# State-space kernel: skip term by ScalarE, a third turned set, three state pairs added by GpSimd, a new order within a pair

### What does this kernel compute?

```python
gate = sigmoid(x @ W2 + b2)
u = sigmoid(causal_depthwise_conv(x @ W1 + b1, conv_w, conv_b))
xp = u @ x_proj_w
delta = softplus(xp[..., :64] @ dt_proj_w + dt_proj_b)
Bm, Cm = xp[..., 64:80], xp[..., 80:]
dA = exp(delta[..., None] * A)
dBu = delta[..., None] * Bm[:, :, None, :] * u[..., None]
h_t = dA_t * h_{t-1} + dBu_t                 # for each channel and state
y_t = einsum('bdn,bn->bd', h_t, C_t) + u * D_skip
x = layernorm(x + y * gate @ Wo + bo)
x = layernorm(x + local_attention_and_ffn(x))   # two layers, not touched
```

### What does the change do?

The skip term is written to pY by ScalarE (a scaled copy of u) instead of a matmul, except in the first pair; the summing of a half waits for it. Set 3 is turned too, which makes six turned units a pair instead of four, with eight more product activations; the buffers for the third product come from laying two constants over state buffers. In units 3, 5 and 15 GpSimd adds the two weighted states, and TensorE sums one tile instead of two. The order in which the side work stands between the units is new on all four engines.

```diff
+        maskf = hb[1][:, 0, 0:256].rearrange("p (j k) -> p j k", j=2)
+        cwb = hb[0][:].rearrange("p k (c j) -> p (k c) j", j=4)
         csb = msb("csb", [128, NG, 2, T])
-        TURNED_SETS = [5, 7]
+        TURNED_SETS = [3, 5, 7]
+        ADDED = [3, 5, 15]
         TURNED = {NG * h + g: (j, h) for j, g in enumerate(TURNED_SETS) for h in range(NH)}
         SPREAD = [q for q in range(NQ) if q not in TURNED]
...
@@ -533,19 +535,19 @@
 
             def skip_rows(n, h):
 
-                if below(n, 1):
-                    pe.wait_ge(b1_done, 1)
-                else:
-                    pe.wait_ge(yg_done, NH * n + h - 1)
+                pe.wait_ge(b1_done, 1)
                 nc.tensor.matmul(pY[:, h, :], diagD[:, h, :], u[:, h, :, :].rearrange("p s t -> p (s t)"),
                                  start=True, stop=False, skip_group_check=True).then_inc(y_init, 1)
 
             def sum_states(n, q):
 
                 pe.wait_ge(hc_done, NQ * n + q + 1)
-                for k in range(2):
+                if q % NG == 0 and not below(n, 1):
+                    pe.wait_ge(y_init, NH * n + q // NG + 1)
+                states = 1 if q in ADDED else 2
+                for k in range(states):
                     mm = nc.tensor.matmul(pY[:, q // NG, :], ident[:], hb[HB[q]][:, k, :], start=False,
-                                          stop=(q % NG == NG - 1 and k == 1), skip_group_check=True)
+                                          stop=(q % NG == NG - 1 and k == states - 1), skip_group_check=True)
                 mm.then_inc(ysum, 1)
 
             def variance_rows(n):
@@ -554,57 +556,58 @@
 
             def step(i, first, last):
                 for q in range(NQ):
-                    if q == 0:
+                    if q == 0 and not last:
                         if not first:
                             pe.wait_ge(gate_e, i)
-                        turn_du(i, 0)
-                    if q == 1 and not last:
                         transposes(i + 1)
-                    if q == 10 and not first:
-                        if not last:
-                            pe.wait_ge(sig_e, i + 2)
-                        out_rows(i - 1)
+                    if q == 1:
+                        turn_du(i, 1)
                     if q == 15 and not last:
-                        pe.wait_ge(sp_a, i + 2)
-                        bT_rows(i + 1)
+                        pe.wait_ge(gate_e, i + 1)
+                        turn_du(i + 1, 0)
                     if q < NQ - 1:
                         b_rows(i, q + 1)
                     elif not last:
                         b_rows(i + 1, 0)
-                    if q == 2 and not last:
+                    if q == 1 and not last:
+                        u_rows(i + 1, 0)
                         u_rows(i + 1, 1)
                     if q == 3 and not last:
                         u_rows(i + 1, 2)
-                    if q == 10 and not last:
+                    if q == 8 and not last:
+                        pe.wait_ge(sig_e, i + 2)
                         xp_rows(i + 1)
-                    if q == 11 and not last:
-                        pe.wait_ge(bc_f_done, i + 2)
+                    if q == 9 and not last:
                         if not first:
                             pe.wait_ge(sq, i)
+                        pe.wait_ge(bc_f_done, i + 2)
                         dt_rows(i + 1)
-                    if q == 13 and not first:
+                    if q == 11 and not first:
                         if not last:
                             pe.wait_ge(sp_a, i + 2)
                         variance_rows(i - 1)
-                    if q == 15:
+                    if q == 12 and not last:
+                        pe.wait_ge(sp_a, i + 2)
+                        bT_rows(i + 1)
+                    if q == 13:
+                        if not last:
+                            pe.wait_ge(bT_copied, i + 2)
                         if not first:
                             pe.wait_ge(x_done, i)
-                        if not last:
-                            pe.wait_ge(bT_copied, i + 2)
                         gate_rows(i)
                     if q >= 2:
                         sum_states(i, q - 2)
                     elif not first:
                         sum_states(i - 1, NQ + q - 2)
-                    if q == 1:
+                    if q == 1 and first:
+                        skip_rows(i, 0)
+                        skip_rows(i, 1)
+                    if q == 5 and not last:
+                        u_rows(i + 1, 3)
+                    if q == 7 and not first:
                         if not last:
-                            u_rows(i + 1, 0)
-                        skip_rows(i, 0)
-                        turn_du(i, 1)
-                    if q == 6 and not last:
-                        u_rows(i + 1, 3)
-                    if q == 8:
-                        skip_rows(i, 1)
+                            pe.wait_ge(sig_e, i + 2)
+                        out_rows(i - 1)
 
 
             transposes(0)
@@ -628,6 +631,7 @@
             b_rows(0, 0)
             pe.wait_ge(sp_a, 1)
             bT_rows(0)
+            turn_du(0, 0)
             pe.wait_ge(bT_copied, 1)
             pairs(pe, step)
 
@@ -953,6 +957,13 @@
                                                   scale=bT[:, b, 2 * g + k:2 * g + k + 1])
                 mm.then_inc(prod_made, 1)
 
+            def skip_scaled(n, h):
+
+                act.wait_ge(yg_done, NH * n + h - 1)
+                act.wait_ge(u_sig, n + 1)
+                nc.scalar.activation(pY[:, h, :], u[:, h, :, :].rearrange("p s t -> p (s t)"), ACT.Identity,
+                                     scale=dsk[:, h:h + 1]).then_inc(y_init, 1)
+
             def square(n):
                 act.wait_ge(wo_ps, n + 1)
...
@@ -968,35 +979,62 @@
 
             def step(i, first, last):
                 for q in range(NQ):
-                    if q == 0 and not last:
+                    if q == 0:
+                        duT_copy(i, 0)
+                    if q == 1 and not last:
                         x_copy(i + 1)
+                    if q == 1:
+                        decay(i, 4)
+                        duT_copy(i, 1)
+                        products(i, 0)
+                    if q == 2 and not first:
+                        skip_scaled(i, 0)
+                    if q == 2:
+                        decay(i, 5)
                     if q == 3:
                         products(i, 1)
+                        decay(i, 6)
+                    if q == 4:
+                        decay(i, 7)
+                    if q == 4 and not first:
+                        skip_scaled(i, 1)
+                    if q == 5:
+                        products(i, 2)
+                        decay(i, 8)
+                    if q == 6:
+                        decay(i, 9)
+                    if q == 7 and not last:
+                        u_sigmoid(i + 1, False)
+                    if q == 7:
+                        decay(i, 10)
+                    if q == 7 and not first:
+                        square(i - 1)
                     if q == 8 and not last:
-                        u_sigmoid(i + 1, False)
+                        xp_copy(i + 1, False)
+                    if q == 8:
+                        decay(i, 11)
+                    if q == 9:
+                        decay(i, 12)
                     if q == 10:
-                        if not first:
-                            square(i - 1)
-                        if not last:
-                            xp_copy(i + 1, False)
-                    if q == 12 and not last:
+                        decay(i, 13)
+                    if q == 11 and not last:
                         softplus(i + 1, False)
-                    ahead = q + NDA - 1
-                    if ahead < NQ:
-                        decay(i, ahead)
-                    elif not last:
-                        decay(i + 1, ahead - NQ)
-                    if q == 0:
-                        duT_copy(i, 0)
-                        duT_copy(i, 1)
-                    if q == 1:
-                        products(i, 0)
-                    if q == 12 and not first:
+                    if q == 11 and not first:
                         rsqrt(i - 1)
+                    if q == 11:
+                        decay(i, 14)
+                    if q == 12:
+                        decay(i, 15)
                     if q == 13 and not last:
                         bT_copy(i + 1)
+                        decay(i + 1, 0)
+                    if q == 14 and not last:
+                        decay(i + 1, 1)
                     if q == 14:
                         gates(i, first)
+                    if q == 15 and not last:
+                        decay(i + 1, 2)
+                        decay(i + 1, 3)
 
             x_copy(0)
             act.wait_ge(weights, LOADED)
...
@@ -1006,7 +1044,7 @@
```

(44 more changed lines are left out.)

### What did one profiled run look like?

The page is one execution under the profiler, slowest core; times in us unless marked ns, Lnnn a source line. Parts: engine busy times, 40 slices in busy tenths (PEclk is TensorE's granted clock), DMA queues, the critical chain, the costliest instruction groups (busy, mean ns, idle before and its releaser), DMA issues. The chain is left out here.

```text
span 1251.4 us, 23091 instructions
## 1 busy us (share of the span) xinstructions
PE 1155.0 (92%) x8090; PEld 629.9 (50%) x8090; DVE 953.4 (76%) x998; ACT 871.4 (70%) x2086; POOL 924.3 (74%) x483
## 2 busy tenths in 40 slices
PE   5899999999999986789999998898799999998895
PEld 2444444454444432456666665433456666665442
DVE  3899999999999994778887785244877888775255
ACT  2767777787877752488888888432588888888443
POOL 1688979788887972799999997000899999996601
PEclk8799999999999998899999999999999999999998
DMA  6321404122130401310110100000111011000002
GB/s 186 131 94 51 144 0 144 52 91 85 59 132 3 135 1 37 65 27 17 25 25 23 25 13 19 9 0 1 28 25 25 17 25 25 23 22 10 1 0 68
DMA packets 41722, 58.27 MB, mean 47 GB/s; under 512 B 7386, under 2 KB 28612, under 8 KB 41668
## 3 DMA queue, kind: packets, MB, share of 16 engines
q1 hardware_dynamic: 41668, 57.57, 15.6%
HBM read 40.51 MB, written 2.36 MB: 34 GB/s over the span
## 5 line engine op out<-in xcount | busy, mean ns | idle before, releaser
L1514 POOL TENSOR_TENSOR hb<-hb,csb 128x1024 f32<-128x1024 f32 x128 | 300.4, 2361 | 70.9 <-DVE hb L1192 70.8
L1192 DVE TENSOR_TENSOR_SCAN hb<-dA,pB 128x1024 f32<-128x1024 f32 x128 | 291.5, 2285 | 11.2 <-PE pB L528 5.6
L547 PE MATMUL pY<-hb,ident 128*128 128x512 f32 x512 | 240.5, 593 | 0.6 <-POOL hb L1514 0.6
L1545 POOL TENSOR_TENSOR qk<-t 128x1024 f32<-128x1024 f32 x64 | 151.3, 2365 | 115.6 <-DVE t L1317 115.6
L1070 ACT ACTIVATE P<-P,rn 128x128 f32<-128x128 f32 x512 | 198.0, 391 | 0.0
L1552 POOL TENSOR_TENSOR rn<-floored,minus_half 128x16 f32<-128x16 f32 x64 | 190.6, 2978 | 0.0
L931 ACT ACTIVATE dA<-delta,nA 128x510 f32<-128x510 f32 x256 | 165.2, 710 | 10.5 <-DVE hb L1192 6.2
L681 PE MATMUL pA<-wqkv,hT 128*128 128x512 f32 x256 | 129.5, 631 | 21.1 <-ACT qk_sq L1043 14.5
L1565 POOL TENSOR_TENSOR P<-P,rs 128x1024 f32<-128x1024 f32 x64 | 121.5, 1899 | 32.0 <-DVE rs L1344 32.0
L547 PEld LDWEIGHTS pY<-hb,ident 128*128 128x128 f32 x512 | 94.4, 190 | 91.7 <-issue 82.2
L1183 DVE TENSOR_TENSOR pB<-du,pB 128x1024 f32<-128x1024 f32 x96 | 116.4, 1212 | 8.9 <-PE pB L531 4.8
(11 more groups left out here) (164 smaller groups left out, 2364.3 us busy)
## 6 DMA issues: line engine op xcount, KB each, us to landing
csb<-c_rows SPq DMA_DIRECT2D x64, 512.0 KB, 4.7
Vm<-V SPq DMA_DIRECT2D x64, 128.0 KB, 2.3
hT<-xT SPq DMA_DIRECT2D x64, 64.0 KB, 1.8
xin<-in_L_attn_x SPq DMA_DIRECT2D x8, 256.0 KB, 4.1
x0T<-xT SPq DMA_DIRECT2D x2, 1024.0 KB, 11.4
out<-rows SPq DMA_DIRECT2D x8, 256.0 KB, 3.6
wqkv<-in_L_ffn_wqkv SPq DMA_DIRECT2D x2, 768.0 KB
w1f<-in_L_ffn_w SPq DMA_DIRECT2D x2, 341.0 KB
```

Source lines behind the costliest of these rows:

```text
L547: mm = nc.tensor.matmul(pY[:, q // NG, :], ident[:], hb[HB[q]][:, k, :], start=False, stop=(q % NG == NG - 1 and k == 1), skip_group_check ...
L1192: nc.vector.tensor_tensor_scan(hb[HB[q]][:].rearrange("p k t -> p (k t)"), dA[q % NDA][:].rearrange("p k s t -> p (k s t)"), pB[:, q % 2]. ...
L1514: nc.gpsimd.tensor_tensor(hb[HB[q]][:], hb[HB[q]][:], csb[:, q % NG], ALU.mult).then_inc(hc_done, 1)
L1545: nc.gpsimd.tensor_tensor(qk[j][:], t1[j % 2][:], t2[j % 2][:], ALU.add).then_inc(A["qk_rotated"], 1)
```

### How fast was the old version?

| what | us |
|---|---|
| time, median of 3 runs (1252.07 to 1252.45) | 1252.33 |
| the profiled execution: its time | 1253.24 |
| its span | 1251.4 |
| busy in the span: TensorE, VectorE | 1155.0, 953.4 |
| busy in the span: ScalarE, GpSimd | 871.4, 924.3 |

### What did the forecast say?

TensorE was taken to bound the state-space stage; its net saving of 3.4 us a pair capped the gain near 27 us. About 2.4 us a pair, 19 us in all, gave 1233 us, range 1226 to 1247.

### Did it help?

Faster: a run takes 1.6% less time than it did.

The changed kernel takes 1232.61 us, the median of four runs (1228.27 to 1233.25), against 1252.24 us for the kernel before (1252.07 to 1252.45). The ratio is 0.9839 with a 95% interval of 0.9823 to 0.9856: 19.6 us or 1.6% faster. The profiled execution took 1232.75 us with a span of 1231.0 us.

What follows compares the result with a forecast made beforehand.

Steps and rivals of the forecast that it cites:

- TensorE's saving: State-space stage, TensorE: five f32 matmuls (4.3 us) less, two turnings 0.88 us more; net about -3.4 us a pair, to 51.6.
- the bound: State-space stage: eight pairs at 3.4 us saved on TensorE limit the gain to about 27 us.
- VectorE had to fall too: State-space stage, VectorE: loses two injections of 1.21 us a pair and comes to about 50.2 us.
- GpSimd holds three adds of 1.27 us: State-space stage, GpSimd: takes over three adds of about 1.27 us a pair and comes to 49.2 us.
- ScalarE holds its new work too: State-space stage, ScalarE: eight more product activations and two skip activations fit, with 9.8 us idle of 48.
- The likeliest gain: State-space stage: about 2.4 us a pair, 19 us in all, after coupled engines, fill and drain; kernel at 1233 us.
- The other side: State-space stage: GpSimd's added units and ScalarE's gating stall TensorE some 4 us a pair; kernel about 1257 us; slower 0.07.

### Why was the prediction right, and which terms were off?

The main cause: the kernel's state-space stage went by TensorE's queue, and the change took 3.4 us of a pair's 55 off that queue while it took 2.8 us (53.07 to 50.30 busy) off VectorE, the next fullest engine. With the pair sums put back on TensorE it is busy 48.00 of 48 us and a pair takes 54.24 us; with the skip matmuls put back it is busy 48.00 of 48 us and a pair takes 53.38 us. Subtracting what each put back, 2.58 and 1.72 us, both leave 51.66 us a pair for the changed kernel. The kernel before took 55.41 us a pair, of which 55.07 were TensorE's work, and the changed one takes 52.14.

- TensorE's saving, five f32 matmuls of 0.86 us less two turnings at 0.44 us extra, to 51.6 us: right. Its work went from 55.07 to 51.66 us a pair, 3.41 less. Eight pairs at this saving were given as the bound, but the first pair keeps its two skip matmuls and gained only 1.7 us. The price of a matmul was read from the starts of consecutive ones. The Trainium skill, page "TensorE: Matmul & The Clock Gate", section "Wait — 56ns, not 53.3ns?", gives 215.7 ns from start to start of 512 columns at the full clock; the trace of the kernel before agrees, with two bf16 matmuls in 0.43 us (223.17 to 223.60). An f32 one takes 0.86 us there, four times one of these.
- VectorE had to fall too, by two injections of 1.21 us to 50.2: right in its end, 50.3 of 52.14 us busy over a whole pair. With those injections back a pair took 53.70 us and the kernel 1240.4 us, with VectorE busy 52.66 us of the pair and TensorE waiting.
- GpSimd holds three adds of 1.27 us: right, they measured 1.27. Its load was given as 49.2 us a pair and is 50.35. The load before was read too low: it was scaled from a window of 48 us to 45.4 us a pair, where a whole pair holds 46.76. ScalarE holds its new work too, 46.63 us of a pair for 42.48.
- The likeliest gain, 2.4 us a pair or 19 us in all, took 1 us a pair off the bound of 3.4 for coupled engines and for fill and drain. As a gain per pair it was mis-sized: inside the loop it was 3.27 us, as TensorE's waiting only went from 0.34 to 0.48 us a pair. What the bound lost, it lost outside: the first pair gained 1.7 us and the last 0.7, and in the profiled run the drain lost 1.9 and the start 1.7, the latter within what the start varies from run to run. That the kernel's 19.6 us came so near to 19 is in part luck.
- The other side, four us of new stalls because ScalarE gates the first sum of a half and GpSimd's added units take 3.6 us, did not come in the loop: TensorE stays busy 47.75 of 48 us. Such waits came in the last pair, where TensorE stood idle 2.41 us for a GpSimd add and 1.09 and 2.66 us for ScalarE's products, and the granted clock fell to 0.50 behind the first.
- The new order alone is no source of gain: with the three moves undone and the order kept, a pair took 56.17 us and the kernel 1256.38 us, slower than before. Whether the three moves need it was not tried.

### What carries over to other kernels?

When two engines are full within a few per cent, taking work off the first is worth no more than the distance to the second; look for a set of moves that brings both down and puts the load on engines with room. Price an engine's queue by the distance of consecutive starts, and check the price by putting one move back at a time: where the engine is full in each of those runs, they must agree on what is left. An order tuned for one distribution of work can be the worse one for another.

### What did the runs show of the hardware that was not expected?

In the last pair of the changed kernel an idle stretch of 2.41 us on TensorE was followed by a granted clock of 0.50, the lower level (1.2 GHz for 2.4), from 411.5 to 418.0 us. In the drain four matmuls took 3.20 us at that level instead of 1.88, behind idle stretches of only 1.66 and 0.83 us. But the length of an idle stretch doesn't settle it: in the same last pair one of 2.66 us was not followed by a fall, nor was one of 2.40 us in the last pair of the kernel with the skip matmuls put back, nor the 1.66 us of the drain in the kernel with three useless matmuls. What else decides stays open.

The last pair took 51.1 us with the dip, against 48.7 with the skip matmuls put back and no dip. Less work on TensorE thus went with a longer last pair; how much of the 2.4 us is the clock's was not separated. The Trainium skill says on the same page, section "What's actually happening", that the throttled state is the default and "activity releases the throttle". The traces agree in part: each dip told of here came right behind idle stretches, but not every such stretch brought one.

Three matmuls of no use in the last pair moved the dip there by some 14 us. The median was 1.2 us lower, which the changed kernel's own spread covers: its four runs lie 5 us apart, three near 1232.8 us and one at 1228.27. No trace shows the latter, so its cause is open.
